# Cross attention: operand stacks copied within SBUF, one product on GpSimd, transposes one group later

### Which function is being tuned?

```python
q = (dst @ Wq.T).reshape(B, T_q, H, D_K)          # H 16, D_K 16
k = (src @ Wk.T).reshape(B, T_k, H, D_K)
v = (src @ Wv.T).reshape(B, T_k, H, D_K)
scores = jnp.einsum('bqhd,bkhd->bhqk', q, k)
bias = rel_bias[:, rp_bucket]                     # by bucket of the distance
scores = scores + bias[None]
scores = jnp.where(mask, scores, -1000000000.0)
attn = jax.nn.softmax(scores, axis=-1)
out = jnp.einsum('bhqk,bkhd->bqhd', attn, v).reshape(B, T_q, H * D_K)
return out @ Wo.T
```

### What was edited?

The stacks are filled straight from the parts in SBUF, six transfers each, as soon as the part that a transfer needs is there; `parts` has three buffers instead of two. The rows for the far bias are turned round: query stacks get ones by memsets (batch 0 by VectorE at the very start, the others by GpSimd), the key stack gets the bias, and `linear` is made relative to it. The second and third band are loaded after query stack 0, and the first maxima wait for the first band alone. Query batch 0 is projected before the values. In the groups, the product with the inverse sum moves from VectorE to GpSimd, the second transpose (`gather`) is done one group later, and the output projections one group later too.

```diff
-    wa = t("wa", [P, 3, DC, D])
+    probs = t("probs", [P, 2, HG, T])
+    wa = probs[:, 0].rearrange("p h n -> p (h n)")[:, 0:3 * DC * D].rearrange("p (w c d) -> p w c d", w=3, c=DC)
+    ctxl = probs[:, 1, 0:2].rearrange("p h n -> p (h n)").rearrange("p (c b n) -> p c b n", c=DC, b=B)
     wao = t("wao", [P, NG // 2, D])
-    ctxl = t("ctxl", [P, DC, B, P])
...
     q6.append(vals[:].rearrange("p n d -> p (n d)").bitcast(BF16).rearrange("p (h n) -> p h n", h=H))
...
-    parts = [t(f"parts{a}", [P, 3, DC, T], BF16) for a in range(2)]
+    parts = [t(f"parts{a}", [P, 3, DC, T], BF16) for a in range(3)]
     rest = t("rest", [P, DC, T])
     v1 = t("v1", [P, B, H, 2 * DH])
-    probs = t("probs", [P, 2, HG, T])
     ot = t("ot", [P, 2, NG // 2, T])
-    by_query = t("by_query", [P, T])
-    packed = t("packed", [P, T])
...
+    by_query = t("by_query", [P, 2, T])
+    packed = t("packed", [P, 2, T])
+    inv = t("inv", [P, 2, T // 32])
     mx = t("mx", [P, NG, HG * TT])
     shift = t("shift", [HG * TT, 2, 2, P], BF16)
...
+    key_ones = t("key_ones", [2, T], BF16)
     ones_b = t("ones_b", [B, 1])
...
+    row_ones = S("row_ones", B)
...
+    K, V = 0, 3
...
     def turn_of(b):
-        return 2 + 2 * b
+        return 1 if b == 0 else 2 + 2 * b
 
     def q_of(b):
-        return 3 + 2 * b
+        return 2 if b == 0 else 3 + 2 * b
...
-        return [(group // NG - 1, group % NG - 1)] if group > NG and group % NG in (1, 2) else []
+        return [(group // NG - 1, group % NG - 2)] if group > NG and group % NG in (2, 3) else []
...
-        sp.dma_start(hot, i["hot"]).then_inc(table_in.sem, 16)
+        sp.dma_start(hot, i["hot_tail"]).then_inc(table_in.sem, 16)
...
         sp.dma_start(wa[:, 1], i["wa"][:, 1]).then_inc(wk_in.sem, 16)
+        sp.dma_start(flip[:], i["flip"]).then_inc(flip_in.sem, 16)
         sp.dma_start(wa[:, 2], i["wa"][:, 2]).then_inc(wv_in.sem, 16)
-        sp.dma_start(flip[:], i["flip"]).then_inc(flip_in.sem, 16)
...
-        act.dma_start(ident[:], i["ident"]).then_inc(ident_in.sem, 16)
         for b in range(B):
             act.dma_start(xs[:, b * TT:(b + 1) * TT, :], i["x"][b].rearrange("(t p) n -> p t n", p=P)).then_inc(x_in[b].sem, 16)
             if b == 0:
+                act.dma_start(ident[:], i["ident"]).then_inc(ident_in.sem, 16)
                 act.dma_start(wa[:, 0], i["wa"][:, 0]).then_inc(wq_in.sem, 16)
...
-        pool.memset(far_rows[:, 0], 1.0).then_inc(*ones_ready.up())
...
     def begin_vector(dve):
 
+        dve.memset(q6[0][ROW_MASK:P], 1.0).then_inc(*row_ones.up())
         dve.wait_ge(*mask_in(0, 1))
...
     def sync(sp):
-        def store(n):
+        def stack(n):
+
+
+            dst, placed, order = (k6, k_in, K_PARTS) if n == 0 else (q6[n - 1], q_in[n - 1], Q_PARTS)
             for s in range(3):
                 sp.wait_ge(*part_ready[s](0, n + 1))
-                b, o = (0, 0) if n == 0 else (n - 1, 1)
-                store_part(sp, parts_dram, b, o, s, parts[n % 2][:, s]).then_inc(stored.sem, 16)
-
-        def load(n):
-            sp.wait_ge(*stored(0, n + 1))
-            dst, placed = (k6, k_in) if n == 0 else (q6[n - 1], q_in[n - 1])
-            for slot, s in enumerate(K_PARTS if n == 0 else Q_PARTS):
-                sp.dma_start(dst[slot:STACK:len(Q_PARTS)].rearrange("p h n -> p (h n)"),
-                             parts_dram[max(n - 1, 0), min(n, 1), s]).then_inc(placed.sem, 16)
+                for slot in range(len(order)):
+                    if order[slot] == s:
+                        sp.dma_start(dst[slot:STACK:len(order)].rearrange("p (h x) n -> p h (x n)", x=2),
+                                     parts[n % 3][:, s].rearrange("p c n -> p (c n)")).then_inc(placed.sem, 16)
 
         def bias_band(s):
...
@@ -801,34 +799,50 @@
                 sp.dma_start(q6[b][TAIL_ROWS + a:TAIL_ROWS + a + 1, g * HG:(g + 1) * HG, :],
                              shift[:, group % 2, a, :]).then_inc(shift_in[group % 2].sem, 16)
 
+        sp.wait_ge(*linear_ready(0, 4))
+        sp.dma_start(linear_dram.rearrange("s h n -> h s n"), linear).then_inc(tables_out.sem, 16)
         sp.wait_ge(*mask_ready(0, 1))
         for b in range(B):
             sp.dma_start(k6[ROW_MASK:ROW_MASK + 1, :, b * P:(b + 1) * P], spread(maskrow[b:b + 1], H)).then_inc(k_in.sem, 16)
-        sp.dma_start(k6[ROW_FAR:TAIL_ROWS + 2], spread(key_ones[:], H)).then_inc(k_in.sem, 16)
-        sp.wait_ge(*linear_ready(0, 4))
-        sp.dma_start(linear_dram.rearrange("s h n -> h s n"), linear).then_inc(tables_out.sem, 16)
+        sp.dma_start(k6[TAIL_ROWS:TAIL_ROWS + 2], spread(key_ones[:], H)).then_inc(k_in.sem, 16)
         sp.wait_ge(*far_spread(0, 1))
         sp.dma_start(far_dram, far_rows).then_inc(tables_out.sem, 16)
         sp.wait_ge(*tables_out(0, 1))
-        for b in range(B):
-            sp.dma_start(q6[b][ROW_MASK:TAIL_ROWS], far_dram.rearrange("h s n -> s h n")).then_inc(q_in[b].sem, 16)
         bias_band(0)
-        store(0)
-        load(0)
-        for b in range(B - 1):
-            if b < 2:
-                bias_band(b + 1)
-            store(1 + b)
-            load(1 + b)
+        sp.dma_start(k6[ROW_FAR:TAIL_ROWS], far_dram.rearrange("h s n -> s h n")).then_inc(k_in.sem, 16)
+        stack(0)
+        stack(1)
+        bias_band(1)
+        bias_band(2)
+        stack(2)
         send_shift(0)
-        store(B)
-        load(B)
-        for group in range(1, GROUPS):
+        stack(3)
+        send_shift(1)
+        stack(4)
+        for group in range(2, GROUPS):
             send_shift(group)
 
     def gpsimd(pool):
-        for b in range(B):
+        norm.root(pool, 0, 0, neghalf)
+        pool.wait_ge(*norm.rstd_ready(0, 1))
+        pool.memset(q6[1][ROW_MASK:P], 1.0).then_inc(*row_ones.up())
+        pool.wait_ge(*row_ones(0, 2))
+        for b in range(1, B):
             norm.root(pool, 0, b, neghalf)
+        pool.wait_ge(*norm.rstd_ready(0, B))
+        for b in range(2, B):
+            pool.memset(q6[b][ROW_MASK:P], 1.0).then_inc(*row_ones.up())
+        pool.wait_ge(*row_ones(0, B))
+        for group in range(GROUPS):
+            half, over = DH * (group % 2), inv[:, group % 2]
+            pool.wait_ge(*inverse(0, group + 1))
+            if group % 2 == 0 and group >= 4:
+                pool.wait_ge(*pair_done(0, group // 2 - 1))
+            pool.tensor_tensor(packed[:, group // 2 % 2].rearrange("p (b c) -> p b c", c=32)[:, :, half:half + DH],
+                               by_query[:, group % 2].rearrange("p (b c) -> p b c", c=32)[:, :, 0:DH],
+                               bass.AP(tensor=over.tensor, offset=over.offset, ap=[list(x) for x in over.ap] + [[0, DH]]),
+                               ALU.mult).then_inc(*scaled.up())
+            pool.wait_ge(*scaled(0, group + 1))
...
@@ -837,6 +851,7 @@
             bank = 4 + entry % 2
             if u == 0 and group % NG == 0:
                 pe.wait_ge(*q_in[b](0, 1))
+                pe.wait_ge(*row_ones(0, b + 1))
...
@@ -909,15 +922,20 @@
                 pe.wait_ge(*far_ready(0, 4))
                 pe.wait_ge(*unit_ready(0, 2))
                 pe.wait_ge(*k_in(0, 1))
-                pe.wait_ge(*band_in(0, 3))
+                pe.wait_ge(*band_in(0, 1))
                 for u in range(HG):
                     maximum(0, u)
                 turn_max(0)
             pe.wait_ge(*xt_ready(0, b + 1))
+            if b == 1:
+                pe.wait_ge(*part_ready[0](0, 2))
+                pe.wait_ge(*rest_ready(0, 2))
+            project(pe, ps, bank_pair(q_of(b)), wa[:, 0], xnt[b % 2]).then_inc(*q_ps.up())
             if b == 0:
+                pe.wait_ge(*wv_in(0, 1))
                 pe.wait_ge(*part_ready[0](0, 1))
                 pe.wait_ge(*rest_ready(0, 1))
-            project(pe, ps, bank_pair(q_of(b)), wa[:, 0], xnt[b % 2]).then_inc(*q_ps.up())
+                tokens(pe, ps, bank_pair(V), wa[:, 2], ctxl.rearrange("p c b n -> p c (b n)")).then_inc(*v_ps.up())
         for u in range(HG):
             maximum(1, u)
...
@@ -925,6 +943,7 @@
         pe.wait_ge(*v_ready(0, 1))
         pe.wait_ge(*part_ready[0](0, B + 1))
         pe.wait_ge(*rest_ready(0, B + 1))
+        pe.wait_ge(*band_in(0, 3))
...
     def scalar(act):
         def first_part(n, sig, count, bank):
             act.wait_ge(*sig(0, count))
-            if n >= 2:
-                act.wait_ge(*stored(0, n - 1))
-            act.activation(parts[n % 2][:, 0], ps[:, bank:bank + 2, :], ACT.Copy).then_inc(*part_ready[0].up())
+            if n == 3:
+                act.wait_ge(*k_in(0, 1))
+            if n == 4:
+                act.wait_ge(*q_in[0](0, 1))
+            act.activation(parts[n % 3][:, 0], ps[:, bank:bank + 2, :], ACT.Copy).then_inc(*part_ready[0].up())
 
...
         act.wait_ge(*far_ready(0, 4))
-        act.activation(far_rows[:, 1:4].rearrange("h s (k n) -> h (s k) n", n=P),
```

(125 more changed lines are left out.)

### What does the profiler show before the change?

The page is one execution under the profiler, slowest core; times in us unless marked ns, Lnnn a source line. Parts: engine busy times, 40 slices in busy tenths (PEclk is TensorE's granted clock), DMA queues, the critical chain, the costliest instruction groups (busy, mean ns, idle before and its releaser), DMA issues. The chain is left out here.

```text
span 1112.4 us, 11774 instructions
## 1 busy us (share of the span) xinstructions
PE 736.6 (66%) x3984; PEld 455.7 (41%) x3985; DVE 513.1 (46%) x1051; ACT 251.7 (23%) x333; POOL 141.4 (13%) x119
## 2 busy tenths in 40 slices
PE   5447998666767667622888878797351096969680
PEld 2124665344544445401433334343341065656450
DVE  4534886355469554672747466573630010110103
ACT  2302332041013410130341515234110031212110
POOL 1000000011022110320000000000405511111101
PEclk9867999788878788765896969889555599989795
DMA  8883000780003000035312213000032133333307
GB/s 174 211 225 87 3 3 4 292 285 0 1 1 113 0 0 0 0 128 128 87 29 59 58 29 86 0 1 0 1 123 100 64 105 120 103 115 105 122 1 245
DMA packets 59120, 89.10 MB, mean 80 GB/s; under 512 B 9015, under 2 KB 47015, under 8 KB 57698
## 3 DMA queue, kind: packets, MB, share of 16 engines
q1 hardware_dynamic: 53409, 79.85, 24.1%
q10 hardware_dynamic: 2592, 4.00, 1.3%
q0 software_dynamic: 3072, 4.67, 1.2%
HBM read 62.32 MB, written 29.74 MB: 83 GB/s over the span
## 5 line engine op out<-in xcount | busy, mean ns | idle before, releaser
L458 DVE TENSOR_REDUCE mx_sb<-ps 128x1 f32<-128x384 f32 (+3 forms) x176 | 109.1, 641 | 56.7 <-PE ps L1926 53.9
L389 PE MATMUL ps<-k6d_sb,q6d_sb 96*128 96x128 bf16 (+3 forms) x256 | 88.0, 383 | 64.7 <-DMA k6d_sb<-ones_sb 40.3
L443 ACT ACTIVATE probs_sb<-ps 128x1024 f32<-128x1024 f32 (+3 forms) x128 | 85.0, 703 | 171.5 <-PE ps L1930 171.0
L2190 PE MATMUL ps<-xt_sb,w_sb 128*128 128x128 f32 (+1 forms) x256 | 77.7, 465 | 9.5 <-issue 8.0
L288 PE MATMUL ps<-ident_sb,xn_sb 128*128 128x128 f32 x160 | 31.5, 369 | 77.4 <-DVE xn_sb L245 44.4
L2197 PE MATMUL ps<-w_sb,hid_sb 128*128 128x256 f32 x320 | 75.7, 399 | 0.9 <-ACT hid_sb L2235 0.9
L2235 ACT ACTIVATE hid_sb<-ps,b_sb 128x128 f32<-128x128 f32 (+1 forms) x64 | 33.7, 527 | 187.9 <-PE ps L2190 187.0
L2301 DVE COPY xt_sb<-ps 128x1024 f32<-128x1024 f32 x8 | 9.8, 1224 | 140.3 <-PE ps L2179 140.3
L389 PEld LDWEIGHTS ps<-k6d_sb,q6d_sb 96*128 96x128 bf16 x256 | 28.3, 111 | 110.9 <-DVE mx_sb L458 56.0
L410 PE MATMUL ps<-q6d_sb,k6d_sb 98*128 98x512 bf16 (+3 forms) x256 | 66.9, 322 | 7.6 <-ACT probs_sb L443 7.5
L2197 PEld LDWEIGHTS ps<-w_sb,hid_sb 128*128 128x128 f32 x320 | 63.9, 202 | 11.4 <-issue 1.7
(11 more groups left out here) (218 smaller groups left out, 1258.7 us busy)
## 6 DMA issues: line engine op xcount, KB each, us to landing
w_sb<-in_w SPq DMA_DIRECT2D x16, 1024.0 KB, 8.1
parts_dram<-parts_sb SPq DMA_DIRECT2D x39, 256.0 KB, 2.4
k6d_sb<-parts_dram SPq DMA_DIRECT2D x24, 256.0 KB, 4.0
q_sb<-parts_dram SPq DMA_DIRECT2D x18, 256.0 KB
q6d_sb<-parts_dram SPq DMA_DIRECT2D x18, 256.0 KB, 3.9
queues<-zeros_sb SPq DMA_DIRECT2D x1, 4352.0 KB, 26.1
x_sb<-queues SPq DMA_DIRECT2D x8, 544.0 KB, 8.6
returned<-zeros_sb SPq DMA_DIRECT2D x1, 4096.0 KB, 37.3
```

Source lines behind the costliest of these rows:

```text
L389: m = pe.matmul(ps[:, bank, x * n:(x + 1) * n], q6[0:rows_max, h, qt * P:(qt + 1) * P], k6[0:rows_max, h, k0:k1], start=x == 0, stop=False ...
L443: act.activation(probs[:, u % 2, 2 * pair:2 * pair + 2, lo:T], ps[:, bank:bank + 2, lo:T], ACT.Exp, **factor(kt)).then_inc(*way.probs_read ...
L458: dve.tensor_reduce(mx[:, first:first + (len(items) - 1) * apart + 1:apart], ps[:, 4 + entry % 2, 0:len(items) * (k1 - k0)].rearrange("p ( ...
L2190: m = pe.matmul(ps[:, 2 + f % 2, 0:n], w1[:, a, c, f * P:(f + 1) * P], xt[:, a, c, 0:n], start=c == 0, stop=c == DC - 1)
```

### What were the times without the change?

| what | us |
|---|---|
| median of three runs | 1111.47 |
| the profiled execution: its own time | 1114.49 |
| its span in the trace | 1112.4 |
| TensorE busy, matmuls | 736.6 |
| VectorE busy | 513.1 |
| ScalarE busy | 251.7 |
| GpSimd busy | 141.4 |
| last residual of this cross attention starts | 195.62 |
| next stage's first load is issued | 199.49 |

### What was predicted before the run?

The prediction took the head, ahead of a barrier, to be bound by one queue of transfers, not an engine. It summed 28 + 4 - 1 = 31 us off 1111.5, giving 1080 us, range 1069 to 1094.

### Did it help?

The kernel now needs 0.52% more time.

The changed kernel takes 1118.22 us (median of 20 runs, 1116.3 to 1120.19), the kernel before 1112.68 us (20 runs, 1108.97 to 1115.76). The ratio is 1.0052, 95% interval 1.0041 to 1.0063: slower by about half a per cent, where 1080 us were forecast. The profiled execution took 1117.46 us, with a span of 1115.6 us against 1112.4.

What follows compares the result with a forecast made beforehand.

Steps and rivals of the forecast that it cites:

- The wait for transfers ahead of the first maxima goes: Ahead of the first maxima at 63.51: removing stores and their round trip ends TensorE's 19.42 us of idling.
- The first maxima start near 49: Before the barrier: transposes, projections and splits follow without a transfer between them, so maxima start near 49 instead of 63.51.
- The memset on VectorE takes 4 to 7 us, of which 2 to 3 reach the path: Before the mask's first operation at 2.14: memset of 32 x 8192 elements, 4 to 7 us, 2 to 3 on the path.
- Group 0 near 66, group 2 near 76: Before the barrier: scores of group 0 start near 66 instead of 85.62, steady groups near 76 instead of 104.14.
- 28 us forecast for this part: Head before the steady groups: they start near 76 instead of 104.14, 28 us less, VectorE's memset already counted.
- 4 us from the groups, less 1 for the hop to GpSimd: Groups 2 to 15: product leaves VectorE, 4 of at most 8 us gained; last group pays under 1 us.
- The way to a slower kernel was transfers at half the rate: Head: 30 copies at half the DRAM loads' rate keep the queue full until near 110; about 1118 us; slower 0.02.

### Why was the prediction wrong?

**Main cause.** GpSimd's memsets, which fill rows of the query operands with ones, stopped VectorE. The change has GpSimd write these rows (32 partitions by 8192 bfloat16, 6.92 us each) right after it delivers the inverse deviation of batch 0 and of batch 3, which is when VectorE applies it. That step of VectorE, 1.38 us before, took 8.06 us beside one memset and 14.67 us beside two. With the same memsets moved behind that step by three waits the kernel took 1097.99 us instead of 1118.22, and with ones brought by transfers 1097.67 us, against about 1112.4 us for the kernel before. So the measured loss of 5.5 us is a gain of about 14 us from the rest of the change, less 20 us for this collision. With memsets half as long the held steps took 4.64 and 7.85 us and the kernel 1103.71 us, so the cost goes down with their length.

The trace of the kernel before already had the sign. At its very start VectorE casts the mask (4 x 512, from uint8 to float32, within SBUF) while GpSimd's memset of `v_sb` runs until 3.53. That cast took 1.67 us, from 2.14 to 3.81; behind all memsets, in the changed kernel, it took 0.41. In two of the other runs the same memset ended at 3.07 and the cast at 3.35, so there too it was done 0.28 us after the memset. No run was made on this cast alone.

The page "SBUF — State Buffer" of the Trainium skill, section "Who interferes with whom", says that VectorE's two-port modes and GpSimd's instructions take one shared pair of ports, and that "Whoever issues first gets the shared pair for the whole instruction". The trace agrees on the whole instruction: the longest single instruction of the step took 7.09 us, about one memset, instead of 0.41. On who is first it does not: by the records that VectorE instruction (21.25) began 0.03 us ahead of the memset (21.28), and it was VectorE that waited. The page also says that a VectorE instruction with two SBUF inputs contends only with a GpSimd instruction that reads SBUF; the trace agrees, since such a subtraction took 1.23 us in the midst of a memset. That the step ran in a two-port mode is an inference; no run here shows the mode itself.

**Point by point.**

- *The wait for transfers ahead of the first maxima goes.* Right. Before, TensorE idled 19.42 us there until the last band had landed; after, no maxima or scores wait for a query or key operand or for a band; the only wait of that kind left is 0.20 us for a shift.
- *The first maxima start near 49, since the compute chain follows without gaps.* This is the step that failed. The chain was added up from durations of before, as if engines could not slow one another, and GpSimd's memsets were in no term of the sum. The maxima came at 77.4, behind a step held for 14.67 us. Without memsets they came at 54.6.
- *The memset on VectorE takes 4 to 7 us, of which 2 to 3 reach the path.* It took 6.88 us, at the upper end, and moved the first table operation from 9.85 to 14.84. What of that reached the time hangs on the rest. With this memset alone removed, the kernel took 1112.69 us instead of 1118.22, 5.5 us less. With GpSimd's memsets out of the way, the kernel with it (1097.99) and the one without it (1097.67) are the same: in their traces the lead of 4.3 us at group 0 (74.01 against 78.34) melts to 0.8 at the start of the next stage.
- *Group 0 near 66, group 2 near 76.* With the ones brought by transfers, so that no step is held, they were at 74.0 and 87.9. Six of the missing microseconds are TensorE's clock: the four query projections took 5.40, 6.76, 3.70 and 4.90 us, 6.0 us more than four at the 3.70 us that three of them took before (the fourth took 5.63). The granted clock was 0.57 from 36 to 44 us of that run, near its lower level, after TensorE had idled 3.44 us for VectorE; before, it was 1.00 in the same window, and from 13 to 44 us TensorE idled 2.10 us at most. Another 2.3 us is the wait of group 2 for its shift, queued behind the copies of the last query operand. Some 3.6 us stay unexplained. So of 28 us forecast for this part, 16.3 were there.
- *4 us from the groups, less 1 for the hop to GpSimd.* In the traces the sign was right, and the size about: from group 2 to the last addition the changed kernel needs 89.0 us instead of 91.5, and the kernel with the groups changed alone 88.4. The latter took 1111.22 us, ratio 0.9989 (0.9975 to 1.0004), which the timing can't tell from nothing.
- *The way to a slower kernel was transfers at half the rate.* The time of that rival, 1118 us, was hit by accident, and a slower kernel had been given a chance of 0.02. The median copy to a query operand landed 4.7 us after its issue (5.7 in the kernel without memsets, where still no engine waited for one), against 3.9 us for loads of the same size from DRAM elsewhere in the kernel, and from 63.5 to 86 the DMA engines had nothing to do.

The sum that the runs give: about 14 us for everything but the collision (17 in the profiled executions), where 31 were forecast, and 20 us of collision that was not in the forecast.

### What carries over to other kernels?

That GpSimd is idle is not reason enough to place work on it. Look at what VectorE does in the same microseconds: here a step that reads one float32 tile and writes another, both in SBUF, stood still for the whole of a GpSimd memset, while reads of PSUM and subtractions of two tiles did not. The work cost most where both engines start from one signal (here, the inverse deviation). Letting the side work wait for VectorE's step instead took three waits and brought 20 us.

When a change takes away a wait for transfers, the engines' durations of before were measured at the clock of before. Here eight matmuls that had taken 3.70 us took up to 6.76 us in the run without memsets, so such a term is to be given a range.

In a trace, compare an instruction's longest and median duration: 7094 against 408 ns shows this collision in one line. In the kernel before, a cast of 512 elements that took 1.67 us was the hint.

### What did the runs show of the hardware?

- A memset is paid by the element, not by the byte: 32 x 8192 in bfloat16 took 6.88 us on VectorE and 6.92 on GpSimd, and the same bytes as 32 x 4096 in float32 took 3.47 and 3.51. The Trainium skill says on the page "VectorE: DVE Perf Modes", section "Zero memsets can be issued as uint32 (trn2)", that a memset takes one cycle per element whatever the type. The trace agrees that the type does not count, on both engines and for a value other than zero; it gives 0.84 us for 1000 elements of a partition, and no run here shows how many cycles that is.
- Starting 0.03 us ahead did not save VectorE. After batch 0 the first of its four instructions (21.25) started 0.03 us ahead of the memset (21.28) and still took 7.09 us. After batch 3 the memset (60.84) started 0.04 us ahead, and the first instruction took 7.02 us. The second memset (67.70) then held the second instruction, so of two memsets in a row each held one. Single instructions of the changed kernel:

```profile
21.25 7.09 DVE L245 TENSOR_SCALAR xn_sb<-xs_sb,x_mv_sb,x_rstd_sb 128x256 f32<-128x256 f32 x1 [1.16 <-POOL x_rstd_sb L240]
...
60.88 7.02 DVE L245 TENSOR_SCALAR xn_sb<-xs_sb,x_mv_sb,x_rstd_sb 128x256 f32<-128x256 f32 x1 [1.19 <-POOL x_rstd_sb L240]
```
